# Four graph layers on one core: the edge matrix is written by ScalarE instead of GpSimd, the loads change queues, and every engine gets a new order

## The diff under test

`edges_in_place` moves from GpSimd to ScalarE, as an activation with scale -1 and a bias of 1 read from a column of `ones`; the tile `all_ones` and its memset go. SP waits for the first chunk of x before it issues the rest, and takes over three of ScalarE's eight loads. TensorE's first dummies wait for the third count of `s_prep_pool`, not the fourth. The first preparation steps on VectorE are re-ordered. All five lists of calls are in a new order; the calls themselves are the same, except the numbers of dummy matmuls: 13, 14, 24, 4, 3, 17, 4, 2 in the first part (together 81), 0, 0, 23, 23 at the end.

```diff
@@ SP
             load(x_view, x_sb, s_x, 0)
             load(adj_view, adj_sb, s_adj, 0)
+            sp.wait_ge(s_x[0], 16)
             load(x_view, x_sb, s_x, 1)
             load(adj_view, adj_sb, s_adj, 1)
             load(x_view, x_sb, s_x, 2)
+            sp.dma_start(arel_cols[:, :], a_rel.rearrange("r d -> d r")).then_inc(s_w_l1, 16)
+            sp.dma_start(trel_rows[:, :, :], t_rel.partition_broadcast(P)).then_inc(s_w_l1, 16)
             load(adj_view, adj_sb, s_adj, 2)
+            sp.dma_start(l2a_cols[:, :], l2_a.rearrange("(c p) -> p c", p=P)).then_inc(s_w, 16)
@@ GpSimd
-            nc.gpsimd.memset(all_ones[:, :], 1.0).then_inc(s_prep_pool, 1)
...
-            def edges_in_place(g):
-                pool.wait_ge(scores_final, g + 1)
-                pool.wait_ge(mask_done["L2"], g + 1)
...
-                nc.gpsimd.tensor_tensor(group(adj_sb, g).bitcast(F32), all_ones[:, :],
-                                        mask["L2"][:, :], ALU.subtract).then_inc(edges_done, 1)
@@ GpSimd, a group of the middle (g = 8)
+            new_lo(2, 2)
             attention_mask("L0", 8)
+            gru_diff(1, 3)
             rsqrt("L0", 8)
-            new_lo(2, 2)
-            edges_in_place(4)
-            gru_diff(1, 3)
             rsqrt("L2", 5)
             attention_mask("L1", 7)
             new_lo(1, 3)
+            gru_diff(3, 2)
             residual_and_bias(8)
-            gru_diff(3, 2)
@@ ScalarE
+                (a_cols[:, :], l0_a.rearrange("(c p) o -> p (c o)", p=P), s_w_a),
                 (w_aug["L0"][:, 0:D], l0_w, s_w_a),
-                (a_cols[:, :], l0_a.rearrange("(c p) o -> p (c o)", p=P), s_w_a),
...
-                (arel_cols[:, :], a_rel.rearrange("r d -> d r"), s_w_l1),
-                (trel_rows[:, :, :], t_rel.partition_broadcast(P), s_w_l1),
-                (l2a_cols[:, :], l2_a.rearrange("(c p) -> p c", p=P), s_w),
...
+            def edges_in_place(g):
+                act.wait_ge(scores_final, g + 1)
+                act.wait_ge(mask_done["L2"], g + 1)
...
+                nc.scalar.activation(group(adj_sb, g).bitcast(F32), mask["L2"][:, :], ACT.Identity,
+                                     scale=-1.0, bias=ones[:, 0:1]).then_inc(edges_done, 1)
@@ TensorE, the start
-            pe.wait_ge(s_prep_pool, 4)
-            keep_clock_up(17, ps["L1"])
+            pe.wait_ge(s_prep_pool, 3)
+            keep_clock_up(13, ps["L1"])
             open_layer("L0", 0)
             project("L0", 0, None)
+            keep_clock_up(14, ps["L1"])
+            pieces_transposed("L0", 0)
             open_layer("L0", 1)
-            keep_clock_up(3, ps["L1"])
-            pieces_transposed("L0", 0)
             scores_0(0)
             project("L0", 1, None)
-            keep_clock_up(11, ps["L1"])
+            keep_clock_up(24, ps["L1"])
+            mix_0(0)
             pieces_transposed("L0", 1)
-            keep_clock_up(6, ps["L1"])
-            mix_0(0)
...
             open_layer("L1", 0)
+            mix_0(1)
             pieces_transposed("L0", 2)
-            read_flag(0)
+            scores_1(0)
             scores_0(2)
-            scores_1(0)
-            mix_0(1)
-            mix_0(2)
@@ TensorE, a group of the middle
+            hidden_candidate(3, 3, (hidden_done[1], 4))
             mix_0(8)
-            hidden_candidate(3, 3, (hidden_done[1], 4))
...
-            han_projection(8)
             prob_transposed("L2", 5)
             candidate_products(3, 3, (pre_n_done[1], 4))
             new_state_transposed(1, 4, (y_done, 2))
+            han_projection(8)
             mix_2(5)
             update_products(3, 3, (z_done[1], 4))
+            neighbour_sum(2, 4, (new_hN[1], 4))
             open_layer("L0", 9)
-            neighbour_sum(2, 4, (new_hN[1], 4))
```

More of the change, by code:

```diff
@@ L708, in _ @@
             new_lo(1, 10)
+            gru_diff(3, 9)
             residual_and_bias(15)
@@ L1008, in _ @@
-            copy_pieces("L2", 1)
-            layer_1_input(3)
-            reset_gate(1, 0)
             relu_part("L2", 1)
+            candidate(1, 0)
             relation_transposed(3)
-            candidate(1, 0)
             update_gate(1, 0)
+            exponentials("L2", 1)
             elu_negative(4)
-            exponentials("L2", 1)
             elu_exp(4)
+            new_hi(1, 0)
             relu_part("L1", 3)
@@ L1020, in _ @@
             new_nodes(1, 0)
-            new_hi(1, 0)
             exponentials("L1", 3)
-            copy_prob("L1", 3)
+            sum_hi(2, 0)
             relu_transposed("L0", 5)
-            sum_hi(2, 0)
-            open_nodes(1)
             add_hidden_bias(2, 0)
             copy_values_0(5)
+            edges_in_place(1)
+            copy_prob("L1", 3)
+            open_nodes(1)
+            reset_gate(2, 0)
+            copy_pieces("L0", 5)
             open_state(1)
             open_state_hi(1)
-            reset_gate(2, 0)
@@ L1044, in _ @@
-            new_hi(2, 0)
-            new_nodes(2, 0)
             relation_transposed(4)
             relu_part("L2", 2)
+            new_hi(2, 0)
+            elu_negative(5)
+            exponentials("L2", 2)
             candidate(1, 1)
+            elu_exp(5)
+            new_nodes(2, 0)
             update_gate(1, 1)
-            exponentials("L2", 2)
-            sum_hi(3, 0)
-            elu_negative(5)
             relu_part("L1", 4)
             copy_prob("L2", 2)
-            elu_exp(5)
+            add_hidden_bias(3, 0)
@@ L2713, in _ @@
             open_layer("L1", 0)
+            mix_0(1)
             pieces_transposed("L0", 2)
-            read_flag(0)
+            scores_1(0)
             scores_0(2)
-            scores_1(0)
-            mix_0(1)
-            mix_0(2)
             han_projection(1)
             prob_transposed("L1", 0)
+            mix("L1", 0, xn["L1"])
+            mix_0(2)
+            weight_products()
+            open_layer("L1", 1)
+            keep_clock_up(3, ps_mix)
             han_projection(2)
-            mix("L1", 0, xn["L1"])
+            scores_1(1)
@@ L2765, in _ @@
-            update_products(1, 0, None)
+            open_layer("L0", 4)
+            prob_transposed("L1", 2)
+            project("L0", 4, (values_copied["L2"], 0))
+            open_gru(0)
+            neighbour_sum(1, 0, (layer_done["L0"], 1))
+            open_layer("L2", 1)
+            pieces_transposed("L0", 4)
+            mix("L1", 2, xn["L1"])
+            project("L2", 1, (values_copied["L0"], 4))
+            scores_0(4)
+            hidden_candidate(1, 0, None)
+            hidden_reset(1, 0, (layer_done["L0"], 1))
```

1149 lines of the change are left out of this document (568 added, 581 removed).

## What the kernel has to compute

```
for layer in (L0, L1, L2, L3):
    h = maximum(layernorm(x), 0)
    x = x + layer(h, adj)
L0: Wh = h W;  e = leaky_relu(Wh a1 + (Wh a2)^T), masked by adj > 0; softmax; elu(att Wh) han_w + han_b
L1: e[i,j] = leaky_relu(sum_d h[i] h[j] a_rel[r] + time encoding . t_rel[r]), r chosen by adj; softmax; att h
L2: as L0 with other weights, without the elu and the last product
L3: A = (adj != 0);  three times:  m = A^T (h weight[k]);  h = GRU(m, h)
```

## Baseline

| | |
|---|---|
| median of three runs | 514.23 us |
| the profiled execution | 514.43 us, its span 512.6 us |
| TensorE busy | 484.0 us, 94% of the span |
| VectorE busy | 424.4 us, 83% |
| ScalarE busy | 418.8 us, 82% |
| GpSimd busy | 389.1 us, 76% |

### One profiled run, no edit

One profiled execution on the slowest core, in us unless ns is written; L12 is line 12 of the kernel. 1 busy time (PEld: TensorE's weight loads), 2 busy tenths in 40 slices (PEclk: granted clock), 3 DMA queues, 4 the chain that ended last, 5 costly groups with the idle time before them and its releaser, 6 DMA issues.

```text
span 512.6 us, 10644 instructions
## 1 busy us (share of the span) xinstructions
PE 484.0 (94%) x3358; PEld 416.8 (81%) x3358; DVE 424.4 (83%) x1291; ACT 418.8 (82%) x1006; POOL 389.1 (76%) x463
## 2 busy tenths in 40 slices
PE   6778888899999999999999999999999999999997
PEld 6757777788788888888888989888888887888786
DVE  5378698889989998999898998999888886876634
ACT  1788879698888989898989899898988888877742
POOL 5757787798888988898988988898868667663420
PEclk9998999999999999999999999999999999999999
DMA  8990000000000000000000000000000000000001
GB/s 209 256 276 1 2 1 3 1 2 1 2 22 1 22 2 22 1 22 1 1 23 2 22 0 24 1 22 2 22 2 22 1 22 1 22 1 22 21 1 42
DMA packets 20637, 14.40 MB, mean 28 GB/s; under 512 B 2656, under 2 KB 17760, under 8 KB 20576
## 3 DMA queue, kind: packets, MB, share of 16 engines
q1 hardware_dynamic: 18656, 13.24, 9.3%
q10 hardware_dynamic: 1920, 0.40, 0.4%
HBM read 9.44 MB, written 4.19 MB: 27 GB/s over the span
## 4 chain that ended last, share of the span: by engine, by line
PE 66%; ACT 10%; POOL 9%; DVE 9%; issue 5%; DVEq 0%; POOLq 0%
PE ps_side L2614 6%; PE ps_row L2502 4%; PE ps_row L2477 4%; PE ps_z L2620 4%; PE ps_z L2621 3%; PE ps_z L2622 3%; PE ps_side L2620 3%; PE ps_side L2477 3%; PE ps_side L2621 3%; PE ps_side L2622 3%; ACT prob_L L817 3%; PE ps_row L2483 2%; PE ps_row L2589 2%; PE ps_row L2599 2%; PE ps_L L2582 2%
## 5 line engine op out<-in xcount | busy, mean ns | idle before, releaser
L422 POOL TENSOR_TENSOR diff<-hTf,gate_r 128x512 f32<-128x512 f32 x48 | 61.7, 1286 | 23.2 <-ACT gate_r L917 23.2
L817 ACT ACTIVATE prob_L<-prob_L,negm_L 128x128 f32<-128x128 f32 x188 | 72.7, 389 | 1.9 <-DVE negm_L L1674 1.6
L1629 DVE SCALAR_TENSOR_TENSOR xn_L<-x_sb,stats_L,rstd_L 128x128 f32<-128x128 f32 x192 | 65.0, 400 | 8.1 <-POOL rstd_L L406 3.6
L406 POOL TENSOR_TENSOR rstd_L<-veps_L,minus_half 128x4 f32<-128x4 f32 x63 | 65.8, 1045 | 5.3
L427 POOL TENSOR_TENSOR hT_lo<-hTf,hT_hi 128x512 fp32r<-128x512 f32 x32 | 43.6, 1363 | 24.4 <-ACT hT_hi L923 24.3
L2614 PE MATMUL ps_side<-adj_sb,hN 128*128 128x128 f32 x384 | 51.8, 278 | 0.9 <-ACT hN L929 0.8
L1617 DVE BATCH_NORM_STATS2 stats_L<-x_sb 128x6 f32<-128x256 f32 x126 | 46.5, 422 | 4.4 <-DMA x_sb<-in_x_dram 1.8
L2614 PEld LDWEIGHTS ps_side<-adj_sb,hN 128*128 128x128 f32 x384 | 47.3, 192 | 2.8 <-ACT hN L929 1.7
L451 POOL TENSOR_SCALAR mask_L<-adj_sb 128x512 bf16<-128x512 int32 x31 | 46.8, 1511 | 1.5 <-DMA adj_sb<-in_adj_dram 1.2
L1756 DVE SCALAR_TENSOR_TENSOR hTf<-gate_z,gate_r 128x512 f32<-128x512 f32 x48 | 42.9, 894 | 1.0
L1724 DVE TENSOR_TENSOR ag_lo<-ps_side,ag_hi 128x512 fp32r<-128x512 f32 x48 | 32.8, 683 | 10.8 <-ACT ag_hi L890 10.6
(11 more groups left out here) (236 smaller groups left out, 1615.5 us busy)
## 6 DMA issues: line engine op xcount, KB each, us to landing
out_dram<-x_sb SPq DMA_DIRECT2D x16, 256.0 KB, 2.3
x_sb<-in_x_dram SPq DMA_DIRECT2D x1, 768.0 KB, 10.2
adj_sb<-in_adj_dram SPq DMA_DIRECT2D x1, 768.0 KB, 12.7
x_sb<-in_x_dram SPq DMA_DIRECT2D x2, 256.0 KB, 4.7
adj_sb<-in_adj_dram SPq DMA_DIRECT2D x2, 256.0 KB, 5.9
w_ih_sb<-in_L_gnn_w_ih_dram SPq DMA_DIRECT2D x1, 192.0 KB, 7.3
w_hh_sb<-in_L_gnn_w_hh_dram SPq DMA_DIRECT2D x1, 192.0 KB, 4.5
w_l_sb<-in_L_gnn_weight_dram SPq DMA_DIRECT2D x1, 192.0 KB, 4.2
```

Of the source, the lines that this page charges most:

```text
L406: nc.gpsimd.tensor_tensor(rstd[u][:, :], veps[u][:, :], minus_half[:, :], ALU.pow).then_inc(rstd_done[s], 1)
L422: nc.gpsimd.tensor_tensor(diff[k][:, :], hTf[k][:, :], gate_r[k][:, :], ALU.subtract).then_inc(diff_done[k], 1)
L817: last = nc.scalar.activation(part(prob[u], b), part(prob[u], b), ACT.Exp, bias=negm[u][:, b:b + 1], scale=-1.0, accum_out=psum_row[u][:, ...
L1629: last = nc.vector.scalar_tensor_tensor(part(xn[s], b), graph(x_sb, g, b), stats[s][:, b, 1:2], rstd[s][:, b:b + 1].to_broadcast([P, D]), ...
```

## Timing with the edit

The changed kernel took 511.15 us (median of 6 runs, 509.54 to 511.87), the kernel before 514.1 beside it. The forecast was 508.9, the range 502.5 to 517.0. The profiled execution of the changed kernel took 511.87 us, its span 510.0.

The account below looks back on a forecast made before the run. The prediction took TensorE, busy 94% of the span, to bound the kernel. Head -0.3, groups 2 to 4 -1.5, middle -2.5 and tail -1.2 sum to -5.5 us: 514.4 to 508.9 us, range of 8 in 10 502.5 to 517.

Parts of the forecast that it names:

- What bounds it: Whole kernel: TensorE bounds it, busy 318.24 of 320 us in the middle; GpSimd's 21 us are not 21 us of time.
- The edges: 16 operations moved to ScalarE at 0.69 us each, 11.0 us in all; no cost on the path, covered by TensorE's work.
- Rival (b): Middle, edges ahead of `reset_gate(2)`: ScalarE becomes late, 0.69 us for some 11 groups, +7.6, giving 521.5 us; chance 0.08.
- The head and groups 2 to 4: First part: earlier start and lost waits against 20 added dummies, -0.3 us; half of 3.0 us of waits in groups 2 to 4, -1.5.
- one bound: Head, one end of its range: wait of 3.23 us at 40.25 and 1.6 us of lost clock both gone, -4.8 us.
- The middle: 160 to 480 us: small waits of TensorE go, at most 3.2 us; taken -2.5, other end 0.
- The wait for the pieces of L0: At 212.01 us, every second group, 0.29 us: goes, since GpSimd's 1.24 us difference is put ahead.
- The tail: End: ten dummies go, -2.2 us, 0.7 given back, 0.7 for three added, -0.4 for the order of groups 14 and 15: -1.2.
- The sum: Whole kernel: -0.3 - 1.5 - 2.5 - 1.2 = -5.5 us, from 514.4 to 508.9 us; chance 0.48 for 504.5 to 511.5.
- rival (a): Whole kernel: TensorE is full and waits only change place; 512.5 to 514.5 us, chance 0.22.

Follow-up runs that it names:

- edges_only: Kernel before with only the edges moved from GpSimd to ScalarE, every other call in the old order: 517.15 us beside 515.96, ratio 1.0042.
- after_again: The changed kernel run once more with no edit: 511.66 us, ratio 0.9937 to the kernel before.
- head_clock: The changed kernel with 26 dummy matmuls put into four waits of TensorE in the first 86 us: 510.09 us, ratio 0.9902.
- before_clock: The kernel before with 34 dummy matmuls in four of its own waits of the first 100 us: 513.48 us, ratio 0.9948.
- edges_back: The changed kernel with the edges put back on GpSimd, all else in the new order: 513.2 us, ratio 0.9957.
- tail_17: The changed kernel with 17 dummies in place of 23 at both last calls: 509.43 us, ratio 0.9898.
- both_edges_back: The changed kernel with dummies in four early waits, 17 instead of 23 at both last calls, and edges back on GpSimd: 508.92 us, ratio 0.986.

## Looking back

### Why the prediction was right, and where its terms were not

**What bounds it.** Right. 21 us off GpSimd brought no such time; edges_only shows that the move alone, in the old order, is worth nothing.

**The edges.** 0.726 us each instead of 0.69, 11.6 us in all, above the range of 10 to 11. In the middle they cost nothing, as argued. Not foreseen: in the first and last groups their engine is worth 1.8 us in the new order, and moving them alone costs 2.3 in the old one. Rival (b) had the sign of edges_only right and the place wrong.

**The head and groups 2 to 4.** Forecast -0.3 - 1.5 = -1.8; in the profiled pair -1.7 at group 3, with two half-clock stretches against one. That agreement is partly luck. In after_again, without such a stretch, the same call is 4.1 us ahead, and with neither kernel at half clock 2.8 (head_clock and before_clock). So the head was worth more than forecast. Its first step came as worked out: the first transposes at 6.91 instead of 10.20 us. (ScalarE was free at 4.76, not 5.6; my working left out the third load that it lost.) I put the clock into one bound, -1.6 us, as something the change would take away; it is a thing that each execution draws anew, and the new waits of 1.4 us draw as well as the old one of 3.23.

**The middle.** This term failed in size and in mechanism: -2.5 forecast, as waits that go. From group 3 to 10 the traces of the changed kernel give 1.3 us here and 1.8 in after_again, and the runs give 0.35 to 1.2 for middle and tail together. The wait for the pieces of L0 went, as its 1.24 us of chain said, but I named the wrong successor: not `hidden_candidate(3)`, but the pieces of L2 and the scores behind them. Over 165 to 360 us (line, shape, count, total us, mean ns, idle before them):

```profile
L2516 PE MATMUL ps_row<-piecesT_L,chosen 128*128 128x128 bf16 x56 | 8.9, 219 | 0.5
...
L2511 PE MATMUL ps_row<-unit_b,pieces_L 128*128 128x128 bf16 x14 | 3.1, 224 | 0.8 <-POOL pieces_L L471 0.2
```

1.3 us of small waits, one of each in every group, replaced 1.1 us of waits, the larger of them in every second group. So the idle time did not fall, and yet two groups took 55.24 us (263.72 - 208.48) instead of 55.57. edges_only, in which that wait is gone too, has 0.1 of these 0.33 us; edges_back has all of them. So most of it comes with the new order, wherever the edges are written, and no wait in the profile accounts for it. Its cause stays open.

**The tail.** -1.2 forecast; in the profiled pair +0.4 (1.3 + 1.7 = 3.0 ahead at group 10, 2.6 at the end). Ten dummies went, and waits took the place of about half of them: from 440 to 480 us TensorE was idle 0.3 us before and 1.3 after.

```profile
440.00:480.00 40.00, 39.70 (x241) 33.21 (x240) 30.70 (x66) 29.57 (x57) 21.21 (x22) 1.00 0.05 14
...
440.00:480.00 40.00, 38.69 (x220) 30.48 (x220) 28.67 (x63) 30.56 (x58) 21.58 (x21) 1.00 0.05 13
```

The ten were 2.2 us. `neighbour_sum(1, 14)`, ahead of them, starts at 446.70 instead of 449.50, and `neighbour_sum(3, 14)`, behind them, at 476.86 instead of 480.09: a lead of 2.8 became 3.2. I gave back 0.7 of the 2.2, and by this measure should have given back 1.8. That the last dummies lie on the path was right: the lead fell by the 0.6 of the three added ones, and tail_17 measured 12 of them as 1.7 to 2.25 us. The 0.4 that I took for the order of groups 14 and 15 is not seen.

**The sum.** -5.5 forecast, -3.0 by the medians and -2.1 to -2.7 at equal clock. The measured 511.15 lies inside the forecast's own 504.5 to 511.5 by 0.35 us. What was right is the bound, the direction, the head's early start and the price of the last dummies. Middle and tail gave about 1 us instead of 3.7: there the picture of rival (a), in which waits only change place, was the better one (its terms, by the way, add up to 512.4 to 513.4, not to 512.5 to 514.5). That the total still lay so near is in part luck, since the head made up for some of it.

### What to carry to other kernels

Where the bounding engine is busy 99% of a stretch, an operation taken off another engine is worth at most the waits that it causes, and a wait that is removed can uncover the next: look for that one in the same trace before you count the gain. Where the work repeats, judge by the length of the period and not by one wait: here a wait of 0.29 us went (edges_only), and two groups became 0.1 us shorter. Dummy work that keeps the clock up should end when the awaited operand is ready, and no later; compare the two times at each such call. Before small differences are compared, sort the executions by the granted clock.

### What was not expected of the hardware

The time of one and the same kernel spreads over 5 us (511.68 to 517.57 for the kernel before), and most of that goes with its mean granted clock. The profiled executions have their half-clock stretches in the first 105 us, and a wait of 1.4 us lets the clock fall in one execution and not in the next. Filling those waits (head_clock) left a spread of 0.9 us.

GpSimd's addition of two SBUF tiles held VectorE up. Four scalings took 2.18 us beside it and 1.14 without it. Of the four in both_edges_back (shortest, middle and longest in ns) three took 0.35 us; the last began when the addition was under way and took 1.37:

```profile
L1632 DVE SCALAR_TENSOR_TENSOR xn_L<-x_sb,stats_L,rstd_L x4: 347/354/1373, 74.7 to 75.5; 128x128 f32<-128x128 f32 x4
```

Over the whole kernel the rows of such scalings and of the state update fell by 17 us in sum, before

```profile
L1629 DVE SCALAR_TENSOR_TENSOR xn_L<-x_sb,stats_L,rstd_L 128x128 f32<-128x128 f32 x192 | 65.0, 400 | 8.1 <-POOL rstd_L L406 3.6
...
L1756 DVE SCALAR_TENSOR_TENSOR hTf<-gate_z,gate_r 128x512 f32<-128x512 f32 x48 | 42.9, 894 | 1.0
```

and after

```profile
L1629 DVE SCALAR_TENSOR_TENSOR xn_L<-x_sb,stats_L,rstd_L 128x128 f32<-128x128 f32 x192 | 55.3, 352 | 17.6 <-PE ps_L L2584 11.1
...
L1756 DVE SCALAR_TENSOR_TENSOR hTf<-gate_z,gate_r 128x512 f32<-128x512 f32 x48 | 35.3, 737 | 0.9
```

VectorE's busy time fell by 7.6 us only (424.4 to 416.8), since other rows grew. And in edges_back, with the edges on GpSimd, the two rows are 56.5 and 36.4: nearly all of their fall comes with the new order and not with the engine of the edges. How much of it is this contention was not separated.

The Trainium skill ("SBUF — State Buffer", Who interferes with whom) states this: a VectorE instruction with two SBUF inputs contends with a GpSimd instruction that reads SBUF, and the one that comes second waits. The trace agrees: the long scaling began behind the addition (75.44) and ended with it. It is seen to cost TensorE time in the first groups alone; in the middle a group takes the same time with either engine.
